# The bias of an output projection: from two-row matmuls on TensorE to a seed that ScalarE writes into the accumulation bank

## The chip, the cores and the metric

The kernel runs on one core of a Trainium2 chip. The time is that of one execution on the device, in microseconds (us). The engines are named as in the profile: PE is TensorE (PEld its weight loads), DVE is VectorE, ACT is ScalarE, POOL is GpSimd, and SP is the engine that only issues transfers. SBUF is the working memory of 128 partitions; PSUM, in banks of 512 f32 values a partition, is where PE leaves its sums.

## What is computed

One layer of graph attention over 4096 nodes of 1024 features and 16 heads of 64, with a residual and a layer norm. The adjacency is sparse: some eight neighbours a row.

```python
seq = (x @ W_seq).reshape(N, H, DH)
score1 = jnp.einsum('nhd,d->hn', seq, a1)
score2 = jnp.einsum('nhd,d->hn', seq, a2)
scores = leaky_relu(score1[:, :, None] + score2[:, None, :], 0.2)
scores = scores + (1.0 - adj)[None, :, :] * MASK_VAL
attn = softmax(scores, axis=-1)
hidden = jnp.einsum('hij,jhd->ihd', attn, seq).reshape(N, D_IN)
hidden = hidden @ W_out + b_out
out = layernorm(x + elu(hidden))
```

The change concerns `+ b_out` alone.

## The kernel before

The program has two blocks. `project_search_sort` (to about 420 us) computes `seq` and the scores, finds each row's neighbours, sorts the rows by their number, and writes `seq` and one record a row to HBM. `gather_and_finish` does the rest. It first handles rows with too many neighbours in units of 16 (the loops `Fori` over `count`; here one unit, 436 to 530 us), and then goes through 32 tiles of 128 sorted rows. A tile has K neighbours a row, from 4 in the first tile to 18 in the last but one, and once more 4 in the last; 271 in all.

For each tile i the engines share the work, each in the order in which its code is written, with semaphores between them:

- POOL gathers, one indirect transfer for each neighbour slot (`neighbour`, L931), into a ring of 24 buffers `near`. A buffer is free when PE has turned what was in it (`unit_turned`). POOL also loads the residual (`residual`, L937), takes the root (`root`, L943 and L947) and stores the rows (`store`, L951), at fixed places between the gathers.
- DVE computes the scores of the next tile (`scores`), the softmax weights (`weights`), multiplies every gathered slot by its weight (`weigh`, L1015), adds some slots in pairs (L1021), and does the sums of the layer norm for tile i-4 (`add_negative` L1026, `norm` L1034) and i-5 (`shift_by_mean` L1041).
- PE turns the weighed slots into `accT` (`turn`, L1167; eight transposes a slot or pair, which I call a unit), subtracts the f16 part (`take_high`, L1177), and projects tile i-2 (`project`, L1198). The projection splits both operands into a high and a low f16 part; each of its two banks `z_ps[:, c, :]` (c = 0, 1) takes 24 matmuls of 512 columns. The 48 are cut into as many pieces as the tile has units, and a piece goes ahead of each turn.
- ACT takes the exponent of the scores (`exponent`, L1256), copies `accT` to f16 (`high` L1263, `low` L1268), reads each bank twice, once with Exp and once with Relu (`read`, L1277 and L1278), which frees the bank (`z_read`), and scales the finished rows (`finish`, L1283).

The bias enters as the first matmul of each bank's group (L1192): a stationary `lift` of 2 rows holding a constant, and a moving `b_pair` of 2 rows, the f16 high part of the bias and the rest. It is the matmul with `start=True`. It waits for the bank to be read:

```python
if i >= 1:
    pe.wait_ge(z_read, 2 * CH * (i - 1) + 2 * (c + 1))
pe.matmul(z_ps[:, c, :], lift[:, :], b_pair[:, c * 512:(c + 1) * 512], start=True, stop=False)
```

`b_pair` is made once: ACT's queue loads the bias to two partitions before the unit (L1287), ACT copies it to f16 after the unit (L1300), and DVE scales and subtracts (L1120, L1125, L1127). POOL makes two constants for it (L904, L905).

ACT's order in the loop over tiles is high(i-1), read(i-3, 1), exponent(i+1), low(i-1), read(i-2, 0), finish(i-6).

## Time and profile before

| | us |
|---|---|
| three runs, median (lowest to highest) | 1173.41 (1172.23 to 1175.02) |
| the profiled execution | 1174.08 |
| its span, first to last instruction | 1172.3 |

| engine | busy us (share of the span) |
|---|---|
| PE | 1022.4 (87%) |
| PEld | 677.2 (58%) |
| DVE | 889.3 (76%) |
| ACT | 388.9 (33%) |
| POOL | 785.5 (67%) |

The shares are means over stages that differ, so the views by stretch say more than this table. The times of all rows count from the span's first instruction. A row of a group or timeline gives the line, the engine, the operation, what it writes and reads, and the shapes; a bracket at its end is the time that the engine stood idle before it, and what ended it. PE's durations overlap, since its ends are modelled; the distance between starts is what a matmul takes.

### The profile page before, as it was taken

What the parts mean: (1) busy time and instruction counts of PE and PEld (TensorE: products, weight loads), DVE (VectorE), ACT (ScalarE), POOL (GpSimd) and SP (SyncE); (2) the same over time, 40 slices, a digit from 0 to 9 for tenths busy, and PEclk for the clock granted to TensorE, in tenths of its full rate; (3) what the DMA queues carried; (4) which work ended last, traced back from release to release, by engine and by line L of the source; (5) the groups of instructions that cost most, each with busy time, mean ns of one, the idle gap of its engine ahead of it and who ended that gap; (6) DMA issues with size and microseconds to landing.
All of it is one profiled execution on the core that took longest, in us unless ns stands there. A gap on an engine that the chain in (4) does not pass through costs nothing. (4 is left out here: it accounts for less than half of the span.)

```text
span 1172.3 us, 16837 instructions
## 1 busy us (share of the span) xinstructions
PE 1022.4 (87%) x6544; PEld 677.2 (58%) x6544; DVE 889.3 (76%) x1308; ACT 388.9 (33%) x461; POOL 785.5 (67%) x510
## 2 busy tenths in 40 slices
PE   4999998999997915962999999999999999988970
PEld 2466665666664604961555555666666666656630
DVE  6977766687769306965879999999999999887701
ACT  5155645665552100030223323332322222111231
POOL 7839969999991560037646787877888878863113
PEclk9999999999998966985899999999999999989995
DMA  8448997988899919928978999999999999994114
GB/s 348 156 160 318 348 419 262 356 330 314 327 342 308 323 63 259 292 58 287 358 211 226 271 287 294 338 294 316 321 309 312 321 343 352 336 292 148 37 39 141
DMA packets 117348, 316.94 MB, mean 270 GB/s; under 512 B 11127, under 2 KB 61303, under 8 KB 113172
## 3 DMA queue, kind: packets, MB, share of 16 engines
q0 software_dynamic: 49376, 171.59, 45.4%
q1 hardware_dynamic: 57056, 109.39, 28.9%
q10 hardware_dynamic: 10836, 34.88, 7.9%
q8 instruction: 52, 0.85, 0.3%
q14 instruction: 28, 0.23, 0.1%
HBM read 271.52 MB, written 51.97 MB: 276 GB/s over the span
## 5 line engine op out<-in xcount | busy, mean ns | idle before, releaser
L931 POOL DMA_INDIRECT near<-seq_scratch,rec x271 | 305.8, 1128 | 120.9 <-issue 74.0
L1015 DVE TENSOR_TENSOR near<-near,weight_ps 128x1024 f32<-128x1024 f32 x271 | 317.4, 1214 | 1.1
L253 POOL TENSOR_TENSOR adj_in<-adj_in,number 128x4096 f32<-128x4096 f32 x32 | 283.1, 8902 | 31.3 <-DMA adj_in<-in_adj_dram 31.2
L1167 PE MATMUL accT<-identf,near 128*128 128x128 f32 x1760 | 235.4, 279 | 44.9 <-DVE near L1015 44.8
L1167 PEld LDWEIGHTS accT<-identf,near 128*128 128x128 f32 x1760 | 212.2, 144 | 88.8 <-issue 29.0
L529 PE MATMUL seq_ps<-w_hi,xT_hi 128*128 128x352 f16 (+1 forms) x736 | 230.5, 322 | 7.6 <-DVE w_lo L329 7.3
L529 PE MATMUL seq_ps<-w_lo,xT_hi 128*128 128x352 f16 (+1 forms) x736 | 230.1, 321 | 0.0
L1198 PE MATMUL z_ps<-w_out_hi,hT_hi 128*128 128x512 f16 x512 | 194.7, 380 | 0.0
L1198 PE MATMUL z_ps<-w_out_lo,hT_hi 128*128 128x512 f16 x512 | 194.0, 379 | 0.0
L356 DVE MAX8 cand<-adj_in 128x8 f32<-128x1024 f32 x128 | 147.3, 1213 | 20.2 <-POOL adj_in L253 19.5
L532 PE MATMUL seq_ps<-w_hi,xT_lo 128*128 128x352 f16 (+1 forms) x736 | 157.3, 321 | 0.0
L601 ACT ACTIVATE unused<-adj_in 128x4096 bf16<-128x4096 f32 x32 | 115.8, 3619 | 59.1 <-POOL adj_in L253 59.0
L1198 PE MATMUL z_ps<-w_out_hi,hT_lo 128*128 128x512 f16 x512 | 128.8, 384 | 0.0
L529 PEld LDWEIGHTS seq_ps<-w_hi,xT_hi 128*128 128x128 f16 x736 | 72.7, 99 | 51.6 <-DVE w_lo L329 10.4
L532 PEld LDWEIGHTS seq_ps<-w_hi,xT_lo 128*128 128x128 f16 x736 | 72.4, 98 | 42.9 <-issue 0.6
L529 PEld LDWEIGHTS seq_ps<-w_lo,xT_hi 128*128 128x128 f16 x736 | 72.6, 99 | 40.8 <-issue 0.3
L337 DVE TENSOR_TENSOR xT_lo<-xT_ps,xT_hi 128x1024 f16<-128x1024 f32 x32 | 39.2, 1224 | 67.8 <-ACT xT_hi L595 67.5
L1263 ACT ACTIVATE hT_hi<-accT 128x1024 f16<-128x1024 f32 x32 | 32.8, 1024 | 171.6 <-PE accT L1167 171.6
L951 POOL DMA_INDIRECT out_dram<-stage,rec x32 | 43.6, 1362 | 60.3 <-ACT stage L1283 52.0
L1198 PEld LDWEIGHTS z_ps<-w_out_hi,hT_hi 128*128 128x128 f16 x512 | 50.0, 98 | 56.3 <-issue 14.5
L1198 PEld LDWEIGHTS z_ps<-w_out_hi,hT_lo 128*128 128x128 f16 x512 | 50.7, 99 | 51.7 <-issue 1.6
L1198 PEld LDWEIGHTS z_ps<-w_out_lo,hT_hi 128*128 128x128 f16 x512 | 50.1, 98 | 42.4
(190 smaller groups left out, 1103.8 us busy)
## 6 DMA issues: line engine op xcount, KB each, us to landing
adj_in<-in_adj_dram SPq DMA_DIRECT2D x32, 2048.0 KB, 9.8
seq_scratch<-blank SPq DMA_DIRECT2D x32, 520.0 KB, 11.9
xin<-in_x_dram ACTq DMA_DIRECT2D x32, 512.0 KB, 9.7
near<-seq_scratch SPq DMA_DIRECT2D x8, 2048.0 KB, 11.4
seq_scratch<-seq ACTq DMA_DIRECT2D x28, 520.0 KB, 8.8
near<-seq_scratch,rec POOLq DMA_INDIRECT x271, 6.4
stage<-in_L_gnn_W_seq_dram SPq DMA_DIRECT2D x8, 512.0 KB, 10.9
stage<-in_L_gnn_W_out_dram SPq DMA_DIRECT2D x1, 4096.0 KB, 25.7
```

Source lines behind the costliest of these rows:

```text
L253: pool.tensor_tensor(adj_in[:, t % ADJS, :], adj_in[:, t % ADJS, :], number[:, :], ALU.mult).then_inc(is_numbered, 1)
L337: dve.tensor_tensor(xT_lo[:, buf, :, :].rearrange("p (b k) i -> p b k i", b=2), xT_ps[:, :, :, :], xT_hi[:, buf, :, :].rearrange("p (b k) ...
L356: mx = dve.max(cand[:, 0, 8 * q:8 * (q + 1)], adj_in[:, t % ADJS, q * QN:(q + 1) * QN])
L529: pe.matmul(seq_ps[:, par, c, 0:width], xT_hi[:, buf, k, :], part[:, k, c * width:(c + 1) * width], start=(k == 0 and part is w_hi), stop= ...
L532: mm = pe.matmul(seq_ps[:, par, c, 0:width], xT_lo[:, buf, k, :], w_hi[:, k, c * width:(c + 1) * width], start=False, stop=(k == KT - 1))
L601: act.activation(unused[:, :], adj_in[:, t % ADJS, :], ACT.Sign, accum_out=degree[:, t:t + 1]).then_inc(summed, 1)
L931: pool.indirect_dma_start(near[:, n % RING, :], None, seq_d, bass.IndirectOffsetOnAxis(ap=rec[:, TILES[i], s:s + 1].bitcast(U32), axis=0), ...
L951: pool.indirect_dma_start(out, own_rows(i), y[:, i % STAGE, :], None, bounds_check=N - 1).then_inc(out_stored[i % STAGE], 16)
L1015: dve.tensor_tensor(rows, rows, weight[:, i % 2, s, :].rearrange("p (h o) -> p h o", o=1).broadcast_to([P, HEADS, DH]), ALU.mult).then_inc ...
L1167: mm = pe.matmul(accT[:, par, c, :], near[:, ring(i, u[0]), c * P:(c + 1) * P], identf[:, :], start=(j == 0 and c % 4 == 0), stop=(j == le ...
L1198: mm = pe.matmul(z_ps[:, c, :], rows[:, par, k, :], part[:, k, c * 512:(c + 1) * 512], start=False, stop=(j == PER - 1))
L1263: act.activation(hT_hi[:, par, :, :], accT[:, par, :, :], ACT.Copy, scale=H_LIFT).then_inc(hT_high, 1)
```

## The change

A bias of 128 partitions, `bias`, replaces the pair of rows. SP loads it after the unit, where ACT's queue loaded two rows before it. Before the first tile PE writes a product of zeros (`nothing`) to both banks with `start=True`. From then on no projection matmul has `start`: ACT writes the scaled bias into a bank (`seed`) once it has been read, and PE adds all 24 matmuls to it. PE waits for `z_seeded` where it waited for `z_read`.

```diff
+        bias = sb("bias", [P, D], F32)
+        nothing = sb("nothing", [P, 512], F16)
...
                 sp.wait_ge(unit_out, (u + 1) * 16)
                 sp.sem_inc(carried, 1)
+            sp.dma_start(bias[:, :], b_out.partition_broadcast(P)).then_inc(bias_in, 16)
...
-            pool.iota(second_i[:, :], pattern=[[0, 1]], base=0, channel_multiplier=-1).then_inc(const_made, 1)
-            pool.memset(lift[:, :], W_LIFT * H_LIFT / B_LIFT).then_inc(const_made, 1)
+            pool.memset(nothing[:, :], 0.0).then_inc(const_made, 1)
...
-            dve.tensor_copy(second[:, :], second_i[:, :])
...
-            dve.wait_ge(bias_high, 1)
-            dve.tensor_scalar(b_in[:, :], b_in[:, :], B_LIFT, None, ALU.mult).then_inc(mask_made, 1)
-            dve.wait_ge(mask_made, 3)
-            dve.scalar_tensor_tensor(b_pair[:, :], b_high[:, :], second[:, 0:1], b_in[:, :],
-                                     ALU.mult, ALU.add).then_inc(bias_made, 1)
+            dve.wait_ge(mask_made, 2)
...
                         if m == 0:
                             pe.wait_ge(hT_high, i + 1)
-                            pe.wait_ge(bias_made, 1)
-                        if i >= 1:
-                            pe.wait_ge(z_read, 2 * CH * (i - 1) + 2 * (c + 1))
-                        pe.matmul(z_ps[:, c, :], lift[:, :], b_pair[:, c * 512:(c + 1) * 512], start=True, stop=False)
+                        pe.wait_ge(z_seeded, CH * i + c + 1)
...
+            pe.wait_ge(const_made, 4)
+            pe.wait_ge(ring_clear, 1)
+            for c in range(CH):
+                mm = pe.matmul(z_ps[:, c, :], nothing[:, 0:P], nothing[:, :], start=True, stop=True)
+            mm.then_inc(z_clear, 1)
...
+            def seed(i, c):
+
+                if i == 0:
+                    act.wait_ge(z_clear, 1)
+                elif i < NT:
+                    act.wait_ge(z_read, 2 * CH * (i - 1) + 2 * (c + 1))
+                else:
+                    return
+                act.activation(z_ps[:, c, :], bias[:, c * 512:(c + 1) * 512], ACT.Copy,
+                               scale=W_LIFT * H_LIFT).then_inc(z_seeded, 1)
...
-            act.dma_start(b_in[:, :], b_out.partition_broadcast(2)).then_inc(bias_in, 16)
...
-            act.wait_ge(bias_in, 16)
-            act.activation(b_high[:, :], b_in[:, :], ACT.Copy, scale=B_LIFT).then_inc(bias_high, 1)
...
             exponent(0)
+            act.wait_ge(bias_in, 16)
+            for c in range(CH):
+                seed(0, c)
             for i in range(NT):
                 if i >= 1:
                     high(i - 1)
                 if i >= 3:
                     read(i - 3, 1)
+                    seed(i - 2, 1)
                 if i + 1 < NT:
                     exponent(i + 1)
...
                 if i >= FINISH_LAG:
                     finish(i - FINISH_LAG)
+                if i >= 2:
+                    seed(i - 1, 0)
             high(NT - 1)
             read(NT - 3, 1)
             low(NT - 1)
+            seed(NT - 2, 1)
             read(NT - 2, 0)
+            seed(NT - 1, 0)
             read(NT - 2, 1)
+            seed(NT - 1, 1)
             read(NT - 1, 0)
             read(NT - 1, 1)
```

How this moves the instructions shows at three places. The line numbers of the changed kernel differ: there L1185 is the projection, L1157 the turn, L1248 the exponent, L1255 and L1260 the high and low copies, L1270 the seed, L1280 and L1281 the two reads, and L1286 the finish.

On PE, the first projection, which begins after the turns of tile 1 and the first unit of tile 2; before:

```order
L1167 MATMUL accT<-identf,near 128x128 x16
L1192 MATMUL z_ps<-b_pair,lift 128x512
L1198 MATMUL z_ps<-w_out_hi,hT_hi 128x512
L1198 MATMUL z_ps<-w_out_lo,hT_hi 128x512
L1198 MATMUL z_ps<-w_out_hi,hT_hi 128x512
```

and after:

```order
L1157 MATMUL accT<-identf,near 128x128 x16
L1185 MATMUL z_ps<-w_out_hi,hT_hi 128x512
L1185 MATMUL z_ps<-w_out_lo,hT_hi 128x512
L1185 MATMUL z_ps<-w_out_hi,hT_hi 128x512
```

The group now begins with its first product; everything else on PE keeps its order, but for the two zero products ahead of the first turn.

On ACT, one pass of the loop in the middle of the stage (tiles of nine slots); before:

```order
L1263 ACTIVATE hT_hi<-accT 128x1024
L1277 ACTIVATE stage<-z_ps 128x512
L1278 ACTIVATE stage<-z_ps 128x512
L1256 ACTIVATE weight_ps<-score 128x144
L1268 ACTIVATE hT_lo<-accT 128x1024
L1277 ACTIVATE stage<-z_ps 128x512
L1278 ACTIVATE stage<-z_ps 128x512
L1283 ACTIVATE stage<-stage,shift,rstd 128x1024
```

and after:

```order
L1255 ACTIVATE hT_hi<-accT 128x1024
L1280 ACTIVATE stage<-z_ps 128x512
L1281 ACTIVATE stage<-z_ps 128x512
L1270 ACTIVATE z_ps<-bias 128x512
L1248 ACTIVATE weight_ps<-score 128x144
L1260 ACTIVATE hT_lo<-accT 128x1024
L1280 ACTIVATE stage<-z_ps 128x512
L1281 ACTIVATE stage<-z_ps 128x512
L1286 ACTIVATE stage<-stage,shift,rstd 128x1024
L1270 ACTIVATE z_ps<-bias 128x512
```

The seed of the second bank stands between the read of that bank and the exponent; the seed of the first bank stands last, behind the finish.

On SP, the end of the queue of the changed kernel, behind the last wait of the unit's loop:

```order
L888 ISA
L878 REGISTER_ALU
L878 COMPARE_AND_BRANCH
L890 DMA bias<-in_L_gnn_b_out_dram 128x1024
L737 UNCONDITIONAL_BRANCH
```

SP had no transfer behind that loop before; now the bias follows the store of the unit.

## Rows read from the trace of the kernel before

**Rows 1.** Busy time by stretch: us, PE, PEld, DVE, ACT, POOL, clock, DMA, GB/s.
```profile
560.00:650.00 90.00, 90.00 (x493) 51.90 (x492) 75.31 (x118) 25.95 (x43) 54.51 (x52) 0.98 0.85 263
650.00:1000.00 350.00, 350.00 (x2132) 222.74 (x2130) 335.31 (x468) 106.13 (x157) 278.13 (x252) 1.00 0.96 314
1000.00:1072.00 72.00, 63.15 (x390) 44.18 (x389) 56.20 (x74) 14.26 (x21) 49.60 (x50) 0.93 0.86 283
1072.00:1138.00 66.00, 64.88 (x378) 38.60 (x376) 36.15 (x48) 16.58 (x25) 8.89 (x10) 1.00 0.21 48
```

**Rows 2.** Timeline of PE, one tile: start us, duration us, line.
```profile
802.83 1.04 PE L1167 MATMUL accT<-identf,near 128*128 128x128 f32 x8
803.79 0.39 PE L1192 MATMUL z_ps<-b_pair,lift 2*128 2x512 f16 x1
804.11 0.39 PE L1198 MATMUL z_ps<-w_out_hi,hT_hi 128*128 128x512 f16 x1
804.34 0.38 PE L1198 MATMUL z_ps<-w_out_lo,hT_hi 128*128 128x512 f16 x1
...
805.42 1.04 PE L1167 MATMUL accT<-identf,near 128*128 128x128 f32 x8
806.29 0.38 PE L1198 MATMUL z_ps<-w_out_hi,hT_hi 128*128 128x512 f16 x1
```

**Rows 3.** Groups by line, all 64 bias matmuls: busy us, mean ns.
```profile
L1192 PE MATMUL z_ps<-b_pair,lift 2*128 2x512 f16 x64 | 24.6, 385 | 0.0
```

**Rows 4.** What DVE waited for, 560 to 650 us: total us, times, longest.
```profile
DVE shift L1041 <- POOL rstd L947: 6.4, 3, 3.4
DVE row_sum L1004 <- ACT weight_ps L1256: 3.4, 1, 3.4
DVE stage L1026 <- DMA stage<-in_x_dram,rec: 3.2, 3, 1.9
```

**Rows 5.** What DVE waited for, 650 to 1000 us.
```profile
DVE shift L1041 <- POOL rstd L947: 5.3, 14, 0.5
DVE stage L1026 <- DMA stage<-in_x_dram,rec: 2.1, 3, 1.3
```

**Rows 6.** What POOL waited for, 560 to 650 us.
```profile
POOL near L931 <- PE accT L1167: 24.7, 11, 5.5
```

**Rows 7.** What POOL waited for, 650 to 1000 us.
```profile
POOL near L931 <- issue: 48.6, 153, 3.4
POOL near L931 <- PE accT L1167: 9.0, 18, 2.5
```

**Rows 8.** Groups by line and form, ACT's widest write from SBUF to PSUM.
```profile
L1256 ACT ACTIVATE weight_ps<-score 128x288 f32<-128x288 f32 x1 | 0.4, 414 | 19.2 <-DVE score L995 19.2
```

**Rows 9.** Timeline of ACT, the same tile, with the idle time before each.
```profile
803.90 1.02 ACT L1263 ACTIVATE hT_hi<-accT 128x1024 f16<-128x1024 f32 x1 [6.88 <-PE accT L1167]
...
805.30 0.61 ACT L1278 ACTIVATE stage<-z_ps 128x512 f32<-128x512 f32 x1
809.83 0.29 ACT L1256 ACTIVATE weight_ps<-score 128x144 f32<-128x144 f32 x1 [3.93 <-DVE score L995]
...
812.55 0.60 ACT L1277 ACTIVATE stage<-z_ps 128x512 f32<-128x512 f32 x1 [1.48 <-PE z_ps L1198]
...
813.53 1.24 ACT L1283 ACTIVATE stage<-stage,shift,rstd 128x1024 f32<-128x1024 f32 x1
821.65 1.02 ACT L1263 ACTIVATE hT_hi<-accT 128x1024 f16<-128x1024 f32 x1 [6.88 <-PE accT L1167]
```

**Rows 10.** Timeline of POOL and DVE at the start of the gather stage.
```profile
531.81 1.03 POOL L931 DMA_INDIRECT near<-seq_scratch,rec  x1 [0.30 <-issue]
...
540.29 0.22 DVE L987 TENSOR_TENSOR score<-near,offset 128x64 f32<-128x64 f32 x1 [10.58 <-DMA near<-seq_scratch,rec]
```

**Rows 11.** Timeline of ACT, the last read of the projection.
```profile
1138.18 0.60 ACT L1277 ACTIVATE stage<-z_ps 128x512 f32<-128x512 f32 x1 [4.52 <-PE z_ps L1198]
```

**Rows 12.** Timeline of PE, eight turns after a long wait.
```profile
1036.26 1.97 PE L1167 MATMUL accT<-identf,near 128*128 128x128 f32 x8 [4.40 <-DVE near L1015]
```

More of the change, by code:

```diff
@@ L30 @@
 H_LIFT = 64.0
-B_LIFT = 32.0
 NOWHERE = 1.0e6
@@ L767, in gather_and_finish @@
         zero = sb("zero", [P, 1], F32)
-        b_in = sb("b_two", [2, D], F32)
-        b_high = sb("b_high", [2, D], F16)
-        b_pair = sb("b_pair", [2, D], F16)
-        second_i = sb("second_i", [2, 1], I32)
-        second = sb("second", [2, 1], F32)
-        lift = sb("lift", [2, P], F16)
+        bias = sb("bias", [P, D], F32)
+        nothing = sb("nothing", [P, 512], F16)
         minus = sb("minus", [P, P], F16)
@@ L842, in gather_and_finish @@
         const_made = sem("const_made")
-        bias_high = sem("bias_high")
-        bias_made = sem("bias_made")
+        z_clear = sem("z_clear")
+        z_seeded = sem("z_seeded")
         mask_made = sem("mask_made")
@@ L903, in _ @@
             pool.memset(zero[:, :], 0.0).then_inc(const_made, 1)
-            pool.iota(second_i[:, :], pattern=[[0, 1]], base=0, channel_multiplier=-1).then_inc(const_made, 1)
-            pool.memset(lift[:, :], W_LIFT * H_LIFT / B_LIFT).then_inc(const_made, 1)
+            pool.memset(nothing[:, :], 0.0).then_inc(const_made, 1)
             pool.memset(half[:, :], -0.5).then_inc(const_made, 1)
             pool.memset(tiny[:, :], EPS).then_inc(const_made, 1)
-            pool.wait_ge(const_made, 5)
+            pool.wait_ge(const_made, 4)
             with pool.Fori(0, count) as u:
@@ L1117, in _ @@
             w_low(0, KT)
-            dve.wait_ge(const_made, 5)
+            dve.wait_ge(const_made, 4)
             dve.tensor_scalar(minus[:, :], identf[:, :], -1.0 / H_LIFT, None, ALU.mult).then_inc(mask_made, 1)
-            dve.tensor_copy(second[:, :], second_i[:, :])
             dve.wait_ge(rec_in, 16)
@@ L1198, in project @@
                     mm = pe.matmul(z_ps[:, c, :], rows[:, par, k, :], part[:, k, c * 512:(c + 1) * 512],
-                                   start=False, stop=(j == PER - 1))
+                                   start=False, stop=(j == PER - 1), skip_group_check=True)
                     if j == PER - 1:
@@ L1298, in _ @@
                     cp.then_inc(pair_copied, 1)
-            act.wait_ge(bias_in, 16)
-            act.activation(b_high[:, :], b_in[:, :], ACT.Copy, scale=B_LIFT).then_inc(bias_high, 1)
-            act.wait_ge(const_made, 5)
+            act.wait_ge(const_made, 4)
             for k in range(2, KT):
```

## The prediction

> **What bounds the kernel now.** The span has three parts: the projection and search up to about 420 us, one unit of dense rows up to 530 us, and the gather stage, in which the edit lies, from 530 us to the end. So the first view to read is the table of busy time by stretch [rows 1]. From 560 to 1000 us PE is busy in all of 440 us. A busy PE is only a modelled end, so the timeline is the second view: in [rows 2] each matmul of 512 columns starts about 0.22 us after the one before it, eight turns take 0.87 us (805.42 to 806.29), and nothing stands idle between them. The list of waits has no entry for PE in this stretch either. PE is therefore a real bound from 560 to 1000 us, and again from 1072 to 1138 us, where it is busy 64.88 of 66 us at the full clock.
>
> It is not the only one. DVE is busy 75.3 of 90 us from 560 to 650, but 335.3 of 350 us from 650 to 1000. What it waits for before 650 us is all driven by PE [rows 4]: the root comes from POOL, which stands behind a gather that needs a ring slot that PE has turned; the exponent stands on ACT behind the copy of PE's turned tile; the residual is loaded after PE's projection. That is 6.4 + 3.4 + 3.2 = 13.0 us. After 650 us the same waits are 5.3 + 2.1 = 7.4 us [rows 5]. POOL waits 24.7 us for PE's turns before 650 us [rows 6] and 9.0 us in the 350 us after that [rows 7], where it is busy 278.1 us and spends 48.6 us more between its issues. So up to 650 us PE sets the pace of DVE and POOL; from then on the three are within a few per cent of each other; from 1000 to 1072 us all idle a little in turn (the gathered rows of the large tiles come late); and from 1072 us the last four projections on PE lead to the end.
>
> **The change part by part.** *Removed on PE:* two bias matmuls a tile, 64 in all [rows 3]. Their price is not the 385 ns of the row, which overlaps the next one, but the distance between starts. In [rows 2] the bias matmul starts at 803.79 and its successor at 804.11, so 0.32 us. The turns ahead of it, from 802.83, took 0.96 us to the next start, where eight turns otherwise take 0.87: another 0.09 us. Both extras, this and the 0.10 us by which 0.32 exceeds the usual 0.22, come with the change between weights of 2 and of 128 rows. So a group of matmuls gets 0.41 us shorter, a tile 0.82 us, and PE's work in all 64 x 0.41 = 26.2 us.
> The Trainium skill (TensorE: Matmul & The Clock Gate, Part 2, on LDWEIGHTS) says that PE pulls the next weights ahead of a matmul that still runs. By that a bias matmul would cost the 0.22 us of any other, a tile would gain 0.44 us, and the sum below would be 7.1 us instead of 10.9. The trace does not bear this out here: [rows 2] lose 0.19 us around the bias matmul, so the 0.41 stands.
>
> *The wait that takes its place:* the first matmul of a group now waits for the seed, where the bias matmul waited for the read of the bank. A wait that is met early costs nothing of its own here: the turns wait for DVE and still follow without loss.
>
> *Added on ACT:* 64 writes of 128x512 f32 from SBUF to PSUM. The trace has no such instruction. The nearest are a write to PSUM of 128x288 in 414 ns [rows 8], a floor, and a read of the same bank in 0.59 to 0.61 us [rows 9]. I take 0.6 us, 38 us in all, on an engine that is busy 106 of 350 us. On its path to PE: in the tile of [rows 9] the read of the first bank starts at 812.55, the finish of an older tile ends at 814.8, and the seed would be there by 815.4, while PE comes to the bank after its last turn, which the copy at 821.65 follows: 6 us early. The second bank is read until 805.9 and seeded by 806.5, and PE reaches it at about 812.5, when the first bank is done: 6 us early again. Hidden, as long as PE lags DVE by several us. What is queued behind a seed on ACT is the exponent of the next tile, for which ACT waits 3.93 us anyway, and the copy of the next turned tile, for which it waits 6.88 us. If that cover is gone, 0.6 us a seed come on PE's path; and behind finish also its 1.24 us.
>
> *Moved:* the load of the bias, from two rows at the start of ACT's queue to all 128 partitions on SP's queue, after the unit has been stored. That is when POOL issues its first gathers, and DVE waits 10.58 us for just these [rows 10]. The bias is 0.52 MB, about one gather, and a gather goes out every 1.33 us (0.30 and 1.03). So the first scores come between 0 and 1.3 us later; since the gathers fill the transfers by then, I take 1.0. The bias itself, issued with them, should land with them, by 540.3 us; ACT asks for it only after the first exponent, which follows that same score. The seeds of tile 0 then have until PE's first projection, which comes behind the turns of two tiles.
>
> *At nothing:* the copy, scaling and pairing of the bias on ACT and DVE lie in that same 10.58 us wait of DVE; if it were gone, they would count in the change's favour. POOL's two small constants become one of 128x512, while it waits for DVE's first address. PE's two zero matmuls lie where PE waits for the first weighed rows.
>
> **The sum**, against the profiled execution's own 1174.1 us (span 1172.3; the runs' median is 1173.4, so 0.7 lower).
> 1. 560 to 650 us: PE has 493 matmuls there, and a tile of four units has 32 + 48 + 2 + 2 = 84, so six tiles. PE gains 6 x 0.82 = 4.9 us, and as DVE and POOL have 13.0 and 24.7 us of waits for PE, both follow: -4.9.
> 2. 650 to 1000 us: PE has 2132 matmuls there, which at 52 and seven turns a tile is 20 tiles; it could gain 20 x 0.82 = 16 us, but DVE only the part of its 7.4 us of waits that PE drives. Ends 0 and 7.4; I take the middle, -3.7, since POOL, which feeds the root and the gathers, has 9.0 us to give and so can follow. What is late next is DVE's own work, then POOL's issues.
> 3. 1000 to 1072 us: nothing. The gathers set the pace, and come earlier by what POOL has won. Ends 0 and -2.5 (three tiles x 0.82, if PE is the link between the ring's slots there).
> 4. 1072 to 1138 us: 378 matmuls, four projections of 52 and 21 turns; 4 x 0.82 = -3.3. The last read on ACT waits 4.52 us for PE [rows 11], and all behind it, unchanged, moves along.
> 5. The start: +1.0.
> Sum -10.9: 1163.2 us.
>
> **The rivals.**
> *All of PE's saving arrives:* DVE and POOL make room, as their waits only reflect PE. Then 1174.1 - 26.2 + 1.0 = 1148.9. Against it: DVE's 335 of 350 us. 0.06.
> *Only the tail arrives:* DVE and POOL, already full, take back by 1072 us what was won before 650, for instance because earlier gathers collide with the store and the residual on the same queue. Then -3.3 + 1.0: 1171.8. For it: from 650 to 1000 us POOL's busy time and issues leave 23 of 350 us. Against it: an engine that is full but starts earlier also ends earlier. 0.10.
> *The seed is late:* with PE caught up to DVE, ACT's chain from the scores to the seed (exponent, low copy, two reads, finish, seed: 0.4 + 1.0 + 1.1 + 1.2 + 0.6 = 4.3 us, before 2.5) becomes longer than what PE has left to do. If PE waits the added 1.8 us in the last five tiles, 9.0 of the 10.9 us are gone: 1172.2. 0.06.
> *The clock falls, and it gets slower.* Place: the last ten tiles or so, where PE now runs out of work ahead of DVE. After the wait of 4.40 us in [rows 12] the eight turns took 1.97 us, where they take 0.87 to the next start at the full clock: the granted clock fell to its lower level. If waits of that kind came once a tile and two units ran at that speed, a tile would lose 2 x 0.93 (1.97 less 1.04, both by their rows) = 1.9 us; ten tiles lose 19 us, and with the 10.9 won the time is 1182. It decides from six such tiles on. For it: such waits exist in the large tiles. Against it: PE's new idle time is 0.82 us a tile, in several pieces, and rows 1 show the full clock over 350 us in which DVE and PE run this closely. 0.06.
> On this last the Trainium skill (the same page, Part 1, "A second HAM failure mode") speaks against the change: a PE that goes round its PSUM banks and idles briefly between groups of matmuls can swing between the clock levels. By that rule the time is the 1182 of the rival; this trace bears it out only behind a long wait like that of [rows 12].
>
> **How the numbers follow.** Forecast 0.72, the rivals 0.06, 0.10, 0.06, 0.06. Range: the low end takes step 2 at 7.4, step 3 at 2.5 and step 5 at 0, 1174.1 - 4.9 - 7.4 - 2.5 - 3.3 = 1156.0; the high end takes half of step 1, nothing of step 2 and step 5 at 1.3: 1174.1 - 2.5 - 3.3 + 1.3 = 1169.6, taken as 1170. With the forecast's own tails some 0.2 lie outside. A measurement of this kernel tells 0.2%, 2.3 us, from no change: faster 0.87, the same 0.07 (most of the late seed, part of the tail alone), slower 0.06.
>
> **What would show it.** No two-row matmul, z matmuls starting 0.22 us apart from the first of a group on (else step 1's price is wrong); the tile that is 17.75 us long in [rows 9] shorter by less than 0.8, with PE now idle before its turns, waiting for DVE's weighing; DVE nearer to full from 560 to 650 us; the last four projections 5.2 us a bank; the first score at 541 instead of 540.3. I would be wrong if PE waited for ACT's seed, if DVE's waits for gathers between 1000 and 1072 us grew, or if PE's clock fell between 650 and 1000 us.

## The result, and the profile after

| | before | after |
|---|---|---|
| median of the runs, us (lowest to highest) | 1172.82 (1170.54 to 1175.02) | 1158.66 (1156.07 to 1160.15) |
| the profiled execution, us | 1174.08 | 1160.15 |
| PE busy, us | 1022.4 | 998.7 |
| ACT busy, us | 388.9 | 423.4 |

Both have four runs. The ratio is 0.987 with a 95% interval of 0.9847 to 0.9894: faster by 1.3%, some 14 us where 10.9 was forecast. Direction and range held. The question is which term was too small, and where the rest of the 26.2 us of PE's work went.

The busy time by stretch, after (columns as in [rows 1]):

```profile
560.00:650.00 90.00, 90.00 (x515) 54.88 (x513) 80.54 (x123) 34.12 (x55) 56.91 (x53) 0.98 0.87 270
650.00:1000.00 350.00, 340.29 (x2117) 223.44 (x2116) 336.50 (x474) 128.81 (x199) 282.30 (x257) 1.00 0.96 320
1000.00:1072.00 72.00, 62.34 (x406) 45.62 (x405) 59.51 (x76) 16.62 (x26) 45.22 (x43) 0.92 0.77 254
...
1060.00:1124.00 64.00, 62.68 (x377) 39.29 (x375) 37.04 (x48) 20.63 (x33) 11.38 (x12) 1.00 0.22 50
```

The last row is the tail, which now lies some 12 us earlier. The new thing is in the second row: against [rows 1], where PE was busy 350.00 of 350 us, it now has 9.7 us of idle time, and the granted clock is still 1.00. Up to 650 us PE is as full as before, with 515 matmuls for 493, and DVE does 80.54 us of work for 75.31.

What the engines waited for, 560 to 650 us after (total us, times, longest), to be laid beside [rows 4, 6]:

```profile
POOL near L926 <- PE accT L1157: 19.7, 8, 5.1
...
DVE shift L1036 <- POOL rstd L942: 3.4, 3, 1.7
DVE stage L1021 <- DMA stage<-in_x_dram,rec: 2.1, 2, 1.4
DVE row_sum L999 <- ACT weight_ps L1248: 2.1, 1, 2.1
```

And 650 to 1000 us after, to be laid beside [rows 5, 7]:

```profile
PE accT L1157 <- DVE near L1010: 9.6, 9, 3.3
...
POOL near L926 <- PE accT L1157: 5.2, 13, 1.6
...
DVE shift L1036 <- POOL rstd L942: 2.5, 6, 0.5
```

DVE's waits for the root fell from 5.3 to 2.5 us, POOL's for PE from 9.0 to 5.2. PE waits for DVE's weighing, as the prediction said it would.

The timeline of PE at the head of a group, after; to be laid beside [rows 2]:

```profile
796.80 1.04 PE L1157 MATMUL accT<-identf,near 128*128 128x128 f32 x8
797.67 1.03 PE L1185 MATMUL z_ps<-w_out_hi,hT_lo 128*128 128x512 f16 x4
798.53 0.38 PE L1185 MATMUL z_ps<-w_out_hi,hT_hi 128*128 128x512 f16 x1
798.75 0.38 PE L1185 MATMUL z_ps<-w_out_lo,hT_hi 128*128 128x512 f16 x1
```

The first matmul of the group (798.53) follows the four ahead of it after 0.86, and the next comes 0.22 later. No 0.32 and no 0.09 are left, so the price of 0.41 us a group holds.

The new instruction, in the groups of ACT by line and form:

```profile
L1270 ACT ACTIVATE z_ps<-bias 128x512 f32<-128x512 f32 x64 | 38.5, 603 | 1.1
```

The write takes 603 ns, where 0.6 had been estimated from [rows 8, 9]. One of them in its place, in a timeline of ACT as in [rows 9]:

```profile
803.30 1.25 ACT L1286 ACTIVATE stage<-stage,shift,rstd 128x1024 f32<-128x1024 f32 x1
804.43 0.61 ACT L1270 ACTIVATE z_ps<-bias 128x512 f32<-128x512 f32 x1
808.48 1.02 ACT L1255 ACTIVATE hT_hi<-accT 128x1024 f16<-128x1024 f32 x1 [3.44 <-PE accT L1157]
```

Behind it ACT still waits 3.44 us for PE, so this seed is hidden. Whether all of them are, seed_late tests below.

To see where in the stage the time went, take the first weighing of tile 30 and of tile 8, from timelines of DVE, after:

```profile
644.34 4.61 DVE L1010 TENSOR_TENSOR near<-near,weight_ps 128x1024 f32<-128x1024 f32 x4
...
1058.57 5.74 DVE L1010 TENSOR_TENSOR near<-near,weight_ps 128x1024 f32<-128x1024 f32 x5
```

and before:

```profile
649.19 4.62 DVE L1015 TENSOR_TENSOR near<-near,weight_ps 128x1024 f32<-128x1024 f32 x4
...
1069.66 5.75 DVE L1015 TENSOR_TENSOR near<-near,weight_ps 128x1024 f32<-128x1024 f32 x5
```

From tile 8 to tile 30 it took 420.5 us before and 414.2 after. The same reading cuts every kernel of this study into three pieces: from the first gather to tile 8, from tile 8 to tile 30, and from there to the start of PE's last projection matmul. The middle piece is cut once more, at tile 17 and tile 24: tiles 8 to 16 have seven or eight slots, 17 to 23 nine or ten, 24 to 29 eleven to fourteen. The last column adds up POOL's groups for the gathers, residuals, roots and stores of the stage. All are of one profiled execution each, so a difference of one or two us says nothing; and an execution need not be a typical one: that of after (1160.15 us) is the slowest of its four runs, that of pairs_filled (1145.31) the fastest of its six.

| kernel | to tile 8 | tile 8 to 30 | of that 8 to 17 | 17 to 24 | 24 to 30 | 30 to PE's end | POOL's sum |
|---|---|---|---|---|---|---|---|
| before | 118.7 | 420.5 | 146.0 | 133.1 | 141.4 | 68.1 | 426.5 |
| after | 114.0 | 414.2 | 142.8 | 130.9 | 140.5 | 64.8 | 427.6 |
| back_two | 118.9 | 419.8 | 145.2 | 132.6 | 142.0 | 68.3 | 423.4 |
| back_full | 116.9 | 414.7 | 143.4 | 131.0 | 140.3 | 66.7 | 428.5 |
| less_two | 110.9 | 413.2 | 142.8 | 129.5 | 140.9 | 61.2 | 430.6 |
| seed_late | 113.9 | 414.6 | 143.4 | 131.0 | 140.3 | 69.9 | 427.8 |
| half_norm_before | 117.9 | 421.3 | 145.2 | 134.4 | 141.8 | 69.4 | 425.5 |
| half_norm_after | 112.0 | 413.5 | 140.6 | 131.6 | 141.3 | 64.6 | 425.7 |
| fewer_pairs_before | 117.9 | 422.6 | 145.9 | 131.8 | 144.8 | 68.9 | 414.9 |
| fewer_pairs_after | 113.4 | 409.3 | 143.8 | 121.8 | 143.7 | 65.3 | 416.2 |
| pairs_filled | 111.6 | 405.1 | 142.9 | 129.9 | 132.3 | 65.3 | 416.2 |
| no_eps | 112.8 | 408.5 | 142.8 | 130.2 | 135.6 | 65.1 | 421.1 |
| pairs_and_root | 114.2 | 406.6 | 145.8 | 123.8 | 137.0 | 65.0 | 409.7 |

### The profile page after: what moved, and what is told of

Read it like the earlier page. It is cut to its first block and busy times, and to the rows that moved or that the text cites. A ratio compares the mean times of both kernels' runs of the same rounds, so it can differ in the third digit from the quotient of the medians.

```text
span 1158.4 us, 16773 instructions
## 1 busy us (share of the span) xinstructions
PE 998.7 (86%) x6482; PEld 673.9 (58%) x6482; DVE 885.8 (76%) x1305; ACT 423.4 (37%) x524; POOL 787.4 (68%) x509
## 5 line engine op out<-in xcount | busy, mean ns | idle before, releaser
L926 POOL DMA_INDIRECT near<-seq_scratch,rec x271 | 297.8, 1099 | 110.6 <-issue 75.3
L1157 PE MATMUL accT<-identf,near 128*128 128x128 f32 x1760 | 236.6, 279 | 43.7 <-DVE near L1010 43.6
L1157 PEld LDWEIGHTS accT<-identf,near 128*128 128x128 f32 x1760 | 210.9, 144 | 93.0 <-DVE near L1010 54.6
L1185 PE MATMUL z_ps<-w_out_lo,hT_hi 128*128 128x512 f16 x512 | 194.3, 379 | 0.0
L1185 PE MATMUL z_ps<-w_out_hi,hT_hi 128*128 128x512 f16 x512 | 194.0, 379 | 0.0
L1185 PE MATMUL z_ps<-w_out_hi,hT_lo 128*128 128x512 f16 x512 | 128.5, 383 | 0.0
L336 DVE TENSOR_TENSOR xT_lo<-xT_ps,xT_hi 128x1024 f16<-128x1024 f32 x32 | 39.1, 1223 | 65.0 <-ACT xT_hi L594 64.6
L1255 ACT ACTIVATE hT_hi<-accT 128x1024 f16<-128x1024 f32 x32 | 32.8, 1024 | 132.3 <-PE accT L1157 132.3
L1185 PEld LDWEIGHTS z_ps<-w_out_hi,hT_lo 128*128 128x128 f16 x512 | 50.6, 99 | 51.5 <-issue 1.3
L1248 ACT ACTIVATE weight_ps<-score 128x128 f32<-128x128 f32 (+11 forms) x32 | 9.0, 282 | 191.9 <-DVE score L990 191.9
L1185 PEld LDWEIGHTS z_ps<-w_out_lo,hT_hi 128*128 128x128 f16 x512 | 50.2, 98 | 45.2
```

The source lines that it names most:

```text
L336: dve.tensor_tensor(xT_lo[:, buf, :, :].rearrange("p (b k) i -> p b k i", b=2), xT_ps[:, :, :, :], xT_hi[:, buf, :, :].rearrange("p (b k) ...
L926: pool.indirect_dma_start(near[:, n % RING, :], None, seq_d, bass.IndirectOffsetOnAxis(ap=rec[:, TILES[i], s:s + 1].bitcast(U32), axis=0), ...
L1157: mm = pe.matmul(accT[:, par, c, :], near[:, ring(i, u[0]), c * P:(c + 1) * P], identf[:, :], start=(j == 0 and c % 4 == 0), stop=(j == le ...
L1185: mm = pe.matmul(z_ps[:, c, :], rows[:, par, k, :], part[:, k, c * 512:(c + 1) * 512], start=False, stop=(j == PER - 1), skip_group_check= ...
L1255: act.activation(hT_hi[:, par, :, :], accT[:, par, :, :], ACT.Copy, scale=H_LIFT).then_inc(hT_high, 1)
```

## Experiments on the matmul's price

Three kernels put work back on PE, or take more away, with the seed left as it is.

**back_two** puts a two-row matmul of zeros at the head of each group.

```diff
                         pe.wait_ge(z_seeded, CH * i + c + 1)
+                        pe.matmul(z_ps[:, c, :], nothing[0:2, 0:P], nothing[0:2, :], start=False, stop=False,
+                                  skip_group_check=True)
```

> The changed kernel with a two-row matmul of zeros put back at the head of each of the 64 groups, behind the wait for the seed. Theory (the whole gain is PE's time for those matmuls): the time goes back to that of the kernel before, 1172.8 us, within 2.3, and the matmul again takes 0.32 us to the next start and 0.09 us ahead of it. Rival (part of the gain comes from what else went: the preparation of the bias, the wait for the read in place of the seed, the shorter queue of ACT's start): it stays clearly below, 1163 to 1169.

Measured: 1170.95 us (1166.55 to 1175.03, eight runs), ratio 0.9978 (0.996 to 0.9997). The timeline of PE in back_two:

```profile
803.59 1.04 PE L1157 MATMUL accT<-identf,near 128*128 128x128 f32 x8
804.56 0.39 PE L1180 MATMUL z_ps<-nothing 2*128 2x512 f16 x1
804.88 0.39 PE L1187 MATMUL z_ps<-w_out_hi,hT_hi 128*128 128x512 f16 x1
```

Again 0.97 from the turns and 0.32 behind it. Its three pieces are those of before within 0.8 us. So the gain is PE's time in these two-row matmuls, nearly all of it: for the seed, the new wait and the moved load together some 2 us are left (0.4 to 4.7 by the interval). Each of them alone isn't measured by this run.

**back_full** does the same with all 128 rows of the zeros (`nothing[:, 0:P]`, `nothing[:, :]`).

> The same, but the zeros put back have 128 rows instead of 2. My reading of the 0.19 us lost around a two-row matmul (the change between weights of 2 and of 128 rows) says that this one costs 0.22 us a group instead of 0.41, so about half of the loss of the two-row one: 1158.7 + 14.2 x 0.22/0.41 = 1166.3, within 2. Rival (what is lost is that the first matmul of a group stands behind a wait, whatever its rows): the same 1172.8 as with two rows.

Measured: 1161.94 us (1160.82 to 1163.57, four runs), ratio 0.9903 (0.9887 to 0.9918). The timeline of PE in back_full:

```profile
802.63 1.03 PE L1187 MATMUL z_ps<-w_out_hi,hT_lo 128*128 128x512 f16 x4
803.49 0.38 PE L1180 MATMUL z_ps<-nothing 128*128 128x512 f16 x1
803.71 0.38 PE L1187 MATMUL z_ps<-w_out_hi,hT_hi 128*128 128x512 f16 x1
```

With 128 rows it costs 0.22 us on PE, 0.19 less than with two. So 0.19 of the 0.41 us belongs to the two rows among 128, as the prediction read it from [rows 2]. Whether the two rows of the weights cost it or those of the moving operand isn't separated; both have two here. The Trainium skill's rule that the next weights are pulled ahead (TensorE: Matmul & The Clock Gate, Part 2, on LDWEIGHTS), by which the sum would have been 7.1 us, agrees with these rows of 128-row weights, and not with those of back_two. The expected time was missed: the 13.9 us of PE's work (64 x 0.217) cost only 3.3 us of time by the medians, 3.9 by the ratios. The pieces say where the rest went: to tile 8 it costs 2.9 us and in the tail 1.8, its full price there (six and four tiles of 0.43), but between tile 8 and tile 30 only 0.5.

**less_two** leaves two of the 24 products of each bank out (another 64 x 0.43 = 27.7 us of PE's work).

```diff
+                    if j in (PER - 3, PER - 2):
+                        continue
```

> The changed kernel with 22 instead of 24 products a bank: two of the eight products with the low part of the rows are left out, 0.43 us a group, as much again as the change took from PE. Theory (from 650 to 1000 us DVE and POOL now set the pace, PE only in the first eight tiles and in the tail): 6 x 0.86 = 5.2 us before 650 us, 4 x 0.86 = 3.4 us in the tail, and some 1 us between: 1149, within 3. Rival (PE still sets the pace all along, and half of whatever it saves arrives): a second 14.2 us, 1144.5. Rival (PE is no longer the bound anywhere but in the tail): 1155.

Measured: 1149.74 us (1147.54 to 1152.01, five runs), ratio 0.9794 (0.978 to 0.9807). The time is as expected, though not in each part: by the pieces 3.1 us are won before tile 8, where 5.2 were expected, 3.6 us in the tail, and 1.1 us between tile 8 and 30. There PE just waits longer for DVE's weighing, as its list of waits from 650 to 960 us shows:

```profile
PE accT L1157 <- DVE near L1010: 16.7, 22, 1.6
```

So with the change PE has stopped being the bound in the middle: 9.5 us more of its work, or 19 us less, change it by about 1 us.

## An experiment on the seed

**seed_late** puts three copies of 1024 columns, chained by a semaphore, ahead of each seed on ACT.

```diff
+                for n in range(3):
+                    if holds:
+                        act.wait_ge(held, holds)
+                    act.activation(hold[:, :], bias[:, :], ACT.Copy).then_inc(held, 1)
+                    holds += 1
                 act.activation(z_ps[:, c, :], bias[:, c * 512:(c + 1) * 512], ACT.Copy,
```

> The changed kernel with three more copies of 1024 columns on ACT ahead of each seed, some 3.2 us, to a buffer that nobody reads. In the changed kernel the seeds are there 2.1 to 13 us before PE's first product of the group: over 6 us in the first 16 tiles, 2.1 to 3.3 us in the last 16. Theory (the seed is hidden, with that much cover): only the last 16 tiles feel it, by up to 1.1 us each, partly taken up by PE's idle time, and two or three in the tail: 1160 to 1166. Rival (the seeds already hold PE up): all 3.2 us of each of the late 32 seeds arrive, some 100 us. Rival (the cover is larger than it looks, since PE idles in the late tiles anyway): no change, 1158.7 within 1.5.

Measured: 1164.77 us (1160.21 to 1165.78, six runs), ratio 0.9914 (0.9896 to 0.9932). The time fell in the expected span, but for the most part not by the seed. Up to tile 30 the pieces are those of after. PE's wait for a seed from 650 to 1080 us is small (L1280 is the seed here):

```profile
PE z_ps L1187 <- ACT z_ps L1280: 1.8, 4, 0.9
```

All of the loss, 5.0 us, is behind tile 30, most of it at one place of PE's timeline:

```profile
1106.33 1.03 PE L1169 MATMUL accT<-hT_hi,minus 128*128 128x512 f16 x2 [3.44 <-ACT hT_hi L1257]
1107.16 0.63 PE L1187 MATMUL z_ps<-w_out_hi,hT_hi 128*128 128x512 f16 x1
```

It is what is queued behind the seeds on ACT: PE waited 3.44 us for the copy of the last tile's turned rows, where after has 1.12, and the matmuls behind that wait ran some 2.5 us at the lower of PE's two clock levels (1.2 GHz, a granted clock of 0.50 from 1106.0 to 1108.5 us; 0.63 us instead of 0.38). Wait and clock make 3.7 of the 5.0 us; the rest was lost before, where the granted clock is 0.50 from 1058.0 to 1061.5 us and 0.91 in after. A seed that is 3 us late is still early for PE in all but four places.

## Experiments on what sets the pace between tile 8 and tile 30

The forecast called DVE's own work the next limit. The first pair tests that; the others came out of its result. The whole times alone mislead here, so each is read by the pieces as well.

**half_norm_after** and **half_norm_before** take the layer norm's statistics over the first 512 columns alone, some 0.6 us less DVE work a tile, with the change and without it.

```diff
-                for c in range(CH):
-                    dve.bn_stats(stats[:, par, c, :], yi[:, c * 512:(c + 1) * 512])
+                dve.bn_stats(stats[:, par, 0, :], yi[:, 0:512])
...
```

> The changed kernel with the statistics of the layer norm taken over the first 512 of the 1024 columns: one of the two statistics instructions on DVE is left out, 0.65 us a tile. PE, POOL and ACT keep their work. Theory (from tile 8 to tile 26 DVE now sets the pace, with PE and POOL close behind): those 19 tiles could gain 12 us, but PE idles only 9.6 us there and POOL waits 5.2 us for PE, so 4 to 8 us arrive: 1151 to 1155. Rival (POOL's issues set the pace there): within 1.5 us of 1158.7. Rival (PE still does): the same.

> The same edit on the kernel before, where PE was busy without a gap from 560 to 1000 us. Theory (PE sets the pace there): 0 to 3 us less than 1173.0. Rival (DVE was as much a bound before as after): as much less as in the changed kernel, 4 us or more.

Measured: 1156.16 us (1152.24 to 1158.32, six runs), ratio 0.9863 (0.9828 to 0.9898), and 1174.22 us (1169.56 to 1176.57, twelve runs), ratio 1.0014 (0.9992 to 1.0036). Before the change it gives nothing, as expected. With the change the whole time can't be told from 0.987 either, though by the two intervals a gain of 4 us isn't excluded. The pieces say more. The busy time of after in tiles 8 to 17 and 17 to 24 (columns as in [rows 1]):

```profile
644.34:787.19 142.85, 142.85 (x863) 90.44 (x862) 140.33 (x206) 61.14 (x93) 113.91 (x105) 1.00 0.96 306
787.19:918.11 130.92, 124.75 (x776) 80.89 (x775) 126.34 (x174) 45.10 (x70) 106.56 (x95) 1.00 0.95 316
```

and that of half_norm_after:

```profile
642.71:783.29 140.58, 140.58 (x849) 88.95 (x848) 135.16 (x196) 61.39 (x94) 113.25 (x104) 1.00 0.96 311
783.29:914.89 131.60, 126.77 (x790) 82.74 (x789) 122.54 (x166) 45.09 (x70) 106.97 (x95) 1.00 0.95 314
```

In tiles 8 to 17 DVE is nearly full with the change, 140.33 of 142.85 us, and its list of waits is empty there. half_norm_after takes 5.2 us off its work and 2.3 us arrive; then PE has no idle time left to give. That is little, but the six other kernels that leave DVE's work alone and keep at least part of what the change took off PE's work (back_full, less_two, seed_late, fewer_pairs_after, pairs_filled, no_eps) all take 142.8 to 143.8 us there. In tiles 17 to 24 DVE has 3.8 us less to do and nothing arrives. It waits for POOL's root instead, where after has 1.0 us. From the list of DVE's waits of half_norm_after in these tiles:

```profile
DVE shift L1035 <- POOL rstd L942: 5.7, 6, 1.0
```

So up to tile 17 DVE's work is what is late next, and from there on not DVE's work alone. POOL was the new candidate.

**fewer_pairs_after** and **fewer_pairs_before** add one pair of slots less in tiles of nine and ten neighbours. That is less DVE work, eight turns more on PE a tile, and one instruction less on DVE that reads two operands from SBUF.

```diff
-    pairs = min((k - 2) // 2, 2) if k <= 10 else int(k <= 14)
+    pairs = min((k - 2) // 2, 2) if k <= 8 else int(k <= 14)
```

> The changed kernel with one pair instead of two in the seven tiles of 9 and 10 slots: DVE has one addition less there (1.14 us), PE one unit more to turn (0.87 us). Theory (DVE sets the pace in these tiles, a tile takes 18.5 to 19 us on DVE and 17.0 to 17.8 on PE): some 0.3 to 0.6 us a tile arrive, 2 to 4 us in all: 1155 to 1157. Rival (PE sets the pace): 6 us more, 1165.

> The same edit on the kernel before, where PE had no gap in these tiles and 0.82 us more work in each. Theory (there PE is the bound and the sign turns): 2 to 6 us more than 1173.0. Rival (no bound moved by the change): the same sign and size as in the changed kernel.

Measured: 1152.82 us (1149.6 to 1154.23, six runs), ratio 0.9835 (0.9802 to 0.9869), and 1175.62 us (1172.54 to 1179.18, twelve runs), ratio 1.0033 (1.0012 to 1.0053). The same edit costs 0.3% while PE is the bound, as expected; after the change the median lies below the expected span, and tile 8 to 30 gets 5 us shorter with the edit. The two ratios with the change, 0.987 and 0.9835, have intervals that overlap, so the whole times alone don't settle the gain. By the pieces it lies where the edit is. Tiles 17 to 24 of fewer_pairs_after:

```profile
786.75:908.52 121.77, 121.77 (x790) 83.90 (x788) 118.25 (x167) 43.77 (x69) 96.55 (x94) 1.00 0.99 336
```

They take 9.2 us less than in after. DVE has 8.1 us less to do, POOL 10.0, and PE is now busy throughout. Part of it is paid back in tiles 24 to 30 (3.3 us more): by the starts of its turns PE is 9.2 us behind DVE at tile 24, where in after it is 3.0.

**pairs_filled** has the fewer pairs, and in place of each addition two statistics instructions on DVE, each with one operand from SBUF, of which nobody uses the result.

```diff
+                if 9 <= COUNT[i] <= 10 and s == 5:
...
+                    for c in range(CH):
+                        dve.bn_stats(filled[:, fills, :], bias[:, c * 512:(c + 1) * 512])
+                        fills += 1
```

> The kernel with fewer pairs in the seven tiles of 9 and 10 slots (changed kernel, 1152.8 us), with two statistics instructions of 512 columns on DVE (some 1.3 us, over the bias, results unused) where each left-out addition stood. DVE then has as much to do as in the changed kernel. Theory (those additions cost because POOL's gathers stall beside them: in all runs every gather of over 1.3 us lies beside an addition of two SBUF operands on DVE): the gain stays, 1152 to 1156. Rival (the gain was DVE's time): back to 1158.7 or above, since PE has a unit more to turn in those tiles, up to 1162.

Measured: 1150.04 us (1145.31 to 1154.05, six runs), ratio 0.9818 (0.9793 to 0.9842). By the whole time, which is even below the expected span, the gain stays, as the theory had it. By the pieces it doesn't stay where the edit is. Tiles 17 to 24 of pairs_filled:

```profile
781.77:911.64 129.87, 129.32 (x834) 88.18 (x832) 126.48 (x180) 45.09 (x70) 102.90 (x99) 1.00 0.99 330
```

With DVE's time filled up again (126.48 us for 126.34 in after) they take 1.0 us less than in after, and 8.1 more than in fewer_pairs_after, though POOL keeps 3.7 us of its relief. So in these tiles the gain did hang on DVE's time; there the rival holds and the theory fails. That the whole time is low all the same comes from tiles 24 to 30, in which this kernel has the same instructions as after: 132.3 us for 140.5. Why, these runs don't show.

**no_eps** leaves the addition of 1e-5 ahead of the root out on POOL, one instruction of 202 ns a tile and the step between the two.

```diff
-                pool.tensor_tensor(var[:, q:q + 1], mv[:, q, 1:2], tiny[:, :], ALU.add).then_inc(var_ready, 1)
-                pool.wait_ge(var_ready, i + 1)
...
-                pool.tensor_tensor(rstd[:, q:q + 1], var[:, q:q + 1], half[:, :], ALU.pow).then_inc(root_ready, 1)
+                pool.tensor_tensor(rstd[:, q:q + 1], mv[:, q, 1:2], half[:, :], ALU.pow).then_inc(root_ready, 1)
```

> The changed kernel with one of POOL's two small instructions of the layer norm's root left out (the addition of 1e-5 to the variance), 0.29 us a tile from start to start. Theory (POOL sets the pace from tile 8 to tile 26): 19 x 0.29 = 5.5 us less there at most, and 3 to 6 us in all: 1153 to 1156. Rival (POOL only fills its time, DVE or PE sets the pace): 0 to 1.5 us less.

Measured: 1151.77 us (1150.15 to 1152.27, five runs), ratio 0.9822 (0.9803 to 0.9841), clear of the change's own interval and by the median below the expected span. Leaving out an instruction that touches neither PE nor DVE gives some 5.6 us (0.987 less 0.9822, of 1172.8). It spares POOL more than that instruction: in after 8 of the 32 roots behind it take 1.48 us instead of 0.57, in no_eps the longest takes 0.99. The groups of the root, after and no_eps:

```profile
L942 POOL TENSOR_TENSOR rstd<-var,half 128x1 f32<-128x1 f32 x32 | 25.5, 797 | 2.5
L940 POOL TENSOR_TENSOR rstd<-mv,half 128x1 f32<-128x1 f32 x32 | 19.1, 597 | 5.4 <-DVE mv L1029 4.6
```

But the gain isn't where the theory put it. Tiles 8 to 17 take the same as in after, and tiles 17 to 24 give 0.8 us:

```profile
786.45:916.60 130.15, 124.62 (x775) 80.72 (x773) 126.38 (x174) 45.09 (x70) 105.87 (x90) 1.00 0.98 323
```

DVE has as much to do there as in after. What no_eps wins lies ahead of tile 8 (1.2 us), in tiles 24 to 30 (4.9) and behind PE's last matmul (1.8). Whether by POOL's time or by the root that DVE gets sooner, this run does not tell. no_eps and pairs_filled, the two kernels that gain most from tile 24 to 30, ran on one chip, the other experiments on two others; chip, chance and edit can't be told apart in that piece.

**pairs_and_root** has the fewer pairs, and the addition of 1e-5 on DVE behind the statistics instead of on POOL. It computes all that the reference does.

```diff
-    pairs = min((k - 2) // 2, 2) if k <= 10 else int(k <= 14)
+    pairs = min((k - 2) // 2, 2) if k <= 8 else int(k <= 14)
...
-                pool.tensor_tensor(var[:, q:q + 1], mv[:, q, 1:2], tiny[:, :], ALU.add).then_inc(var_ready, 1)
-                pool.wait_ge(var_ready, i + 1)
...
+                dve.drain()
+                dve.tensor_tensor(mv[:, q, 1:2], mv[:, q, 1:2], tiny[:, :], ALU.add).then_inc(y_step, 1)
```

> Both reliefs of POOL in one kernel that computes everything: one pair instead of two in the tiles of 9 and 10 slots, and the addition of 1e-5 moved from POOL to DVE, behind the statistics (a drain and an instruction on one column, some 0.3 us a tile on DVE). Theory (POOL sets the pace of the changed kernel from tile 8 to tile 26): 7 us of each apart, less what PE and DVE, which are full within 2 to 3%, take back: 1146 to 1151, ratio to the kernel before 0.978 to 0.982. Rival (the two do not add up, since PE has no gap left with fewer pairs): as with either alone, ratio 0.982 to 0.984.

Measured: 1152.34 us (1148.34 to 1154.03, five runs), ratio 0.9821 (0.9795 to 0.9847). That is above the expected span; as the rival has it, the two do not add up, though POOL's sum is the lowest of all, 409.7 us. The busy time in tiles 8 to 17 and 17 to 24 says why:

```profile
643.12:788.88 145.76, 143.94 (x865) 90.22 (x863) 142.25 (x214) 60.19 (x93) 114.00 (x99) 1.00 0.97 310
788.88:912.73 123.85, 123.85 (x802) 85.25 (x801) 119.77 (x173) 45.09 (x70) 92.76 (x87) 1.00 0.98 328
```

In the first DVE has the moved addition to do as well and takes 2.9 us more than in after; in the second PE is busy throughout, with its eight more turns a tile. The versions with fewer pairs beat the change by some 0.4 to 0.5% by their ratios, though none was timed side by side with it, and this one's interval meets the change's at its edge.

Put together, for tiles 17 to 24 with the change, by one execution each: less work for PE (less_two) gives 1.4 us, for DVE (half_norm_after) nothing, for POOL (no_eps, pairs_filled) 0.8 and 1.0, for DVE and POOL at once (fewer_pairs_after) 9.2. There the two stand equally near, and a saving on one of them only uncovers the other.

## Why the prediction was right, and which term was mis-sized

In its own order, after against before, by the pieces above:

1. **560 to 650 us, -4.9.** Measured to tile 8: 118.7 to 114.0, so -4.7. Right, and for the reason given: back_two brings all of it back, back_full 2.9.
2. **650 to 1000 us, -3.7 between 0 and -7.4.** This term was too small. From tile 8 to tile 27 (977.07 after, 988.29 before) it took 332.7 us after and 339.1 before: -6.4, near the upper end of 7.4, which was all that DVE waited for. The price a tile was right; the half that I took between two ends, for want of a row, was not. In [rows 1] PE was busy throughout, and with the change it idles 9.7 us from 650 to 1000: of the 16.4 us that 20 tiles take off its work, that leaves 6.7. From tile 8 on, the idle time begins only at tile 17. Before that PE works off what it is behind DVE: at tile 17 it is 4.4 us behind in after, 10.2 before, by the starts of its turns. What the forecast said of the engine that is late next, DVE's own work, then POOL's issues, fits the pieces: DVE up to tile 17 (half_norm_after gives 2.3 us there, less_two and no_eps nothing), DVE and POOL together from 17 to 24.
3. **1000 to 1072 us, nothing.** From tile 27 to tile 30 81.4 us before, 81.5 after. Right, but that it is so to 0.1 us is luck: in the other kernels this piece takes 75.0 to 84.2 us.
4. **1072 to 1138 us, -3.3.** From tile 30 to PE's last matmul 68.1 to 64.8: -3.3. Right; ACT's last read shows the 5.2 us a bank that were forecast (1118.65 to 1123.83, in a timeline of ACT after):

```profile
1118.65 0.60 ACT L1280 ACTIVATE stage<-z_ps 128x512 f32<-128x512 f32 x1 [3.46 <-PE z_ps L1185]
...
1123.83 0.60 ACT L1280 ACTIVATE stage<-z_ps 128x512 f32<-128x512 f32 x1 [4.09 <-PE z_ps L1185]
```

5. **The start, +1.0.** Wrong: nothing. The first gather before, from a timeline of POOL ([rows 10] begin with the second):

```profile
530.46 1.04 POOL L931 DMA_INDIRECT near<-seq_scratch,rec  x1 [2.71 <-issue]
```

The timeline of SP's queue, POOL and DVE after:

```profile
529.55 0.36 SPq L890 DMA_DIRECT2D bias<-in_L_gnn_b_out_dram  x1
530.31 1.04 POOL L926 DMA_INDIRECT near<-seq_scratch,rec  x1 [2.69 <-issue]
...
540.04 0.23 DVE L982 TENSOR_TENSOR score<-near,offset 128x64 f32<-128x64 f32 x1 [12.93 <-DMA near<-seq_scratch,rec]
```

From the first gather to the first score it takes 9.73 us, before 9.83. The load went out 0.76 us ahead of the first gather and landed after 3.6 us, while few gathers were under way. The step had set its full transfer time against a queue that was not yet full; that this is the reason is my reading, no run varies it.

The five come to 4.7 + 6.4 - 0.1 + 3.3 + 0 = 14.3 us less. Behind PE's last matmul 0.5 us came back (34.5 to 35.0 us), and the profiled executions differ by 13.9. That is 3.0 more than the forecast's 10.9; of it step 2 makes 2.7 and step 5 makes 1.0; steps 1 and 3 and the end take 0.2, 0.1 and 0.5 of it back.

**The rivals.** That all 26.2 us arrive is excluded by PE's new idle time; that only the tail does, by step 1 and 2. The late seed did not come: even 3 us later (seed_late) PE waits 1.8 us for it in 430. The clock did not fall: from 650 to 1000 us it is 1.00 with nine waits of 9.6 us in all, the longest 3.3, and from 1000 to 1072 us it is 0.92, before 0.93.
By the Trainium skill's rule on a second failure mode of the clock (TensorE: Matmul & The Clock Gate, Part 1), these new waits would have been the place for it; this trace does not bear it out.

One sign in the list was a poor one: a tile that is 0.8 us shorter can't be read from one pair of copies, since tiles differ by more than that; over the 19 tiles of step 2 it is 0.34 us a tile.

**What makes POOL late.** Gathers that take 1.00 us alone take up to 2 where DVE reads two operands from SBUF (the pair addition, L1016, and L1021), while the weighing, whose second operand lies in PSUM, leaves them alone. What counts is which of the two began first. A timeline of POOL, after:

```profile
827.72 1.00 POOL L926 DMA_INDIRECT near<-seq_scratch,rec  x1 [0.30 <-issue]
829.03 1.76 POOL L926 DMA_INDIRECT near<-seq_scratch,rec  x1 [0.31 <-issue]
831.09 1.96 POOL L926 DMA_INDIRECT near<-seq_scratch,rec  x1 [0.30 <-issue]
...
847.44 0.99 POOL L926 DMA_INDIRECT near<-seq_scratch,rec  x1 [0.31 <-issue]
```

and one of DVE beside it:

```profile
824.16 4.61 DVE L1010 TENSOR_TENSOR near<-near,weight_ps 128x1024 f32<-128x1024 f32 x4
828.70 1.22 DVE L1016 TENSOR_TENSOR near<-near 128x1024 f32<-128x1024 f32 x1
...
830.96 1.22 DVE L1021 SCALAR_TENSOR_TENSOR stage<-stage 128x1024 f32<-128x1024 f32 x1
...
847.62 1.22 DVE L1016 TENSOR_TENSOR near<-near 128x1024 f32<-128x1024 f32 x1
```

The gathers of 829.03 and 831.09 begin while an addition (828.70, 830.96) runs, and both end 0.87 us after it; that of 827.72 meets weighing but for its last 0.02 us, and that of 847.44 began before the addition, and neither is longer. So it is throughout: after the change 44 gathers began beside a running one of these two, and all 44 ended 0.86 to 0.95 us after its end; 34 of them are those over 1.3 us. The 27 into which such an addition only began took at most 1.08. All long ones of pairs_filled (30) and no_eps (47) began beside a running addition too, and so did the eight roots of 1.48 us in after.
The Trainium skill (SBUF — State Buffer, Who interferes with whom) has such a rule: a DVE instruction with two inputs in SBUF contends with a GpSimd instruction that reads SBUF. These rows agree with it.
That this is how the fewer pairs help is not shown. In pairs_filled, with the additions gone but DVE's time filled up, tiles 17 to 24 get only 1.0 us shorter; in no_eps the long gathers add up to more than in after (34.6 us over 1.0 against 25.0), and it is faster all the same; and a pair fewer also changes when PE frees a slot of the ring. These were not separated.

## What to carry to other kernels

A matmul of few rows among matmuls of 128 costs more than its columns: read its price from the distances of the starts on both sides of it, not from its duration, and see whether an idle engine can write the value into the bank instead. When several engines are nearly full, go stage by stage: a saving on one of them arrives whole where the others wait for it, and in the rest only until it waits for them, and a kernel that doubles the saving shows where that is. The engine that is late next need not be the one with the highest busy share; take a little work from each in turn, and then from two at once, since of two that are equally near neither gives anything alone. Read such a test in the stretch in which its edit lies: the whole time of pairs_filled spoke for one reading, the tiles that its edit changed for the other.

## What the runs showed of the hardware that was not expected

- A write of 128x512 f32 by ACT from SBUF to PSUM takes 603 ns, like a read of the same bank from PSUM (593 and 600 ns).
- A matmul of 512 columns costs 0.22 us on PE with 128 rows, also if its weights are used for that one matmul, and 0.41 with two rows among the others: 0.09 to 0.10 us go on either side of it.
- A GpSimd instruction that begins while VectorE runs an addition with two operands in SBUF is held up until that is done, and one that began first is not: all 44 such gathers of after end 0.86 to 0.95 us behind the addition, the 27 that began first take at most 1.08 us.
- Leaving out a GpSimd addition of 0.2 us a tile, with which 12.9 us of GpSimd's time went in all (32.0 to 19.1), was worth 5.6 us (0.987 to 0.9822). The 27.7 us of matmuls that less_two leaves out were worth 8.9 (0.987 to 0.9794), though TensorE is the busier engine by far, 86% of the span for 68%.
- With its own work cut, GpSimd's gathers did not get shorter: those of no_eps take 1130 ns in the mean, those of the change 1099, by one execution each.
